# Two-block vision transformer: copies of q ahead of the splits, and a repeated product of ones in the last image

## The edit

In the second attention VectorE copies units 6 (of this image, at step 0) and 0 (of the next image, at step 2), both pieces of q, before `out_low` and, at step 0, before the normalisation `norm2`, instead of behind them. The low part of the feed-forward biases is made in the fourth image at step 3 instead of step 2. In the last image TensorE repeats a product of ones, 384 columns wide, whose result is not read: four times ahead of the transposes of the class rows at step 3, and eight times ahead of the last projection.

```diff
                 def ahead_of_last(b, c):
-                    if b == 3 and c == 2:
+                    if b == 3 and c == 3:
                         dve.wait_ge(f["b_high"], 1)
...
+                        if c == 0:
+                            even_unit(b, slot, 6)
+                        if c == 2 and not last:
+                            even_unit(b + 1, 1 - slot, 0)
                         if c:
                             out_low(b, slot, c - 1)
                         elif not first:
...
                             norm2(b + 1, 1 - slot)
                         if c == 1 and not first:
                             residual(b - 1)
-                        if c == 0:
-                            even_unit(b, slot, 6)
-                        if c == 2 and not last:
-                            even_unit(b + 1, 1 - slot, 0)
                         turned_even(b, c, first)
...
+                def repeat_ones(times):
+
+                    for _ in range(times):
+                        nc.tensor.matmul(bank[2][:, 0:3 * P], onesr[:, 0:P], onesr[:, 0:3 * P], start=True, stop=True)
...
                         if last and c == 3:
                             pe.wait_ge(s["smax"], H1 * B)
+                            pe.wait_ge(f["bias"], 1)
+                            repeat_ones(4)
                             pe.wait_ge(f["xc"], 1)
...
                 per_image(image)
+                repeat_ones(8)
                 pe.wait_ge(s["h_done"], B - 1)
                 project(B - 1, (B - 1) % 2)
```

## What the kernel has to compute

```python
q = x @ Wq                                  # 8 heads of 64
k, v = jnp.split(x @ Wkv, 2, axis=-1)
sim = jnp.einsum('bhid,bhjd->bhij', to_heads(q) * scale, to_heads(k))
sim = sim + bias                            # by relative position
sim = jnp.where(causal_mask, -jnp.finfo(sim.dtype).max, sim)
attn = jax.nn.softmax(sim, axis=-1)
out = jnp.einsum('bhij,bhjd->bhid', attn, to_heads(v))
return out.transpose(0, 2, 1, 3).reshape(b, n, h * d) @ Wo + bo
```

## Baseline

| | |
|---|---|
| time, median of 3 runs | 682.46 us (681.98 to 684.86) |
| profiled execution, its time | 685.15 us |
| profiled execution, its span | 683.3 us |
| TensorE busy | 615.5 us (90%) |
| VectorE busy | 489.7 us (72%) |
| ScalarE busy | 323.7 us (47%) |
| granted TensorE clock, mean | 0.965 of full speed |

### Profiler output for the unedited kernel

The page is one execution under the profiler, slowest core; times in us unless marked ns, Lnnn a source line. Parts: engine busy times, 40 slices in busy tenths (PEclk is TensorE's granted clock), DMA queues, the critical chain, the costliest instruction groups (busy, mean ns, idle before and its releaser), DMA issues. The chain is left out here.

```text
span 683.3 us, 11398 instructions
## 1 busy us (share of the span) xinstructions
PE 615.5 (90%) x3836; PEld 498.1 (73%) x3836; DVE 489.7 (72%) x1483; ACT 323.7 (47%) x748; POOL 170.9 (25%) x177
## 2 busy tenths in 40 slices
PE   0868999999869999999987999989999879999997
PEld 0426677776549899999855777767777667888785
DVE  4686887776525555555567888788788859998786
ACT  0322443343235455555514565555555646566462
POOL 2222132233315455554646110120011100000000
PEclk9967999999779999999989999999999999999999
DMA  8008600000159455554423000000000000000001
GB/s 283 25 0 285 219 1 17 16 17 24 40 199 213 145 164 164 163 161 146 155 61 103 17 1 17 17 16 1 17 1 1 1 1 0 1 32 0 32 1 62
DMA packets 34555, 48.20 MB, mean 71 GB/s; under 512 B 3994, under 2 KB 26892, under 8 KB 34376
## 3 DMA queue, kind: packets, MB, share of 16 engines
q1 hardware_dynamic: 32904, 43.34, 20.2%
q0 software_dynamic: 1600, 4.21, 2.0%
HBM read 35.90 MB, written 9.52 MB: 66 GB/s over the span
## 5 line engine op out<-in xcount | busy, mean ns | idle before, releaser
L1953 ACT ACTIVATE prob<-sx,low 128x129 f32<-128x129 f32 (+1 forms) x128 | 56.8, 446 | 41.2 <-DVE low L1768 41.2
L1439 ACT ACTIVATE hraw<-kvbank,b1t 128x324 f32<-128x324 f32 x64 | 34.1, 532 | 52.3 <-PE kvbank L231 44.3
L229 PE MATMUL vkbank<-w2h,htl 128*108 128x256 f32 x192 | 54.3, 283 | 0.0
L231 PE MATMUL vkbank<-w2h,hth 128*108 128x256 f32 x192 | 53.8, 280 | 0.0
L230 PE MATMUL vkbank<-w2l,hth 128*108 128x256 f32 x192 | 53.8, 280 | 0.0
L224 POOL TENSOR_TENSOR w1l<-w,w1h 128x2048 fp32r<-128x2048 f32 x7 | 32.3, 4618 | 69.5 <-ACT w1h L221 69.5
L1768 DVE CUSTOM_DVE_ANT_0 sx<-bank,toeplitz 128x129 f32<-128x129 f32 (+1 forms) x128 | 38.3, 355 | 15.5 <-PE bank L2061 15.5
L229 PE MATMUL kvbank<-xeh,w1l 128*128 128x324 f32 x128 | 42.8, 334 | 2.8 <-ACT hraw L1439 2.0
L2354 ACT ACTIVATE hq<-kvbank,shift 128x512 f32<-128x512 f32 x32 | 22.0, 687 | 44.2 <-PE kvbank L231 43.1
L231 PE MATMUL kvbank<-xeh,w1h 128*128 128x324 f32 x128 | 40.3, 315 | 0.0
L230 PE MATMUL kvbank<-xel,w1h 128*128 128x324 f32 x128 | 40.2, 314 | 0.0
(11 more groups left out here) (491 smaller groups left out, 1926.5 us busy)
## 6 DMA issues: line engine op xcount, KB each, us to landing
w<-in_L_ffn_W SPq DMA_DIRECT2D x16, 1024.0 KB, 8.8
xe<-expert_in SPq DMA_DIRECT2D x8, 324.0 KB
expert_in<-zrow SPq DMA_DIRECT2D x10, 256.0 KB
w<-in_x SPq DMA_DIRECT2D x2, 1024.0 KB, 7.4
xrow<-hrow SPq DMA_DIRECT2D x4, 512.0 KB
w<-in_L_ffn_w SPq DMA_DIRECT2D x2, 1024.0 KB, 7.4
vcls<-class_v SPq DMA_DIRECT2D x8, 256.0 KB, 3.4
out<-xrow SPq DMA_DIRECT2D x8, 256.0 KB
```

Source lines behind the costliest of these rows:

```text
L229: nc.tensor.matmul(to, wl, xh, start=start, stop=False)
L231: return nc.tensor.matmul(to, wh, xh, start=False, stop=stop)
L1439: nc.scalar.activation(hraw[:, m % RING, :], kvbank[:, m % 2, 0:MT * MR], ACT.Gelu, bias=b1t[:, bass.ds(e * KF + m, 1)]).then_inc(s["gelu" ...
L1953: ins = nc.scalar.activation(prob[:, h, at:at + n], sx[i][:, at:at + n], ACT.Exp, bias=low[:, i, t:t + 1], scale=-1.0, accum_out=total[slo ...
```

## A guess before measuring

The prediction took TensorE, nearly without gaps, and a chain through VectorE and ScalarE from image to image as the bound. Savings of 3.5 + 1.0 + 1.5 = 6.0 us, less 0.5 us, gave 677.0 us, likely 674.0 to 680.0.

## Measured

The kernel needs nearly the same time, 0.48% less.

The changed kernel takes 679.13 us (median of 9 runs, 677.51 to 680.19), the kernel before 682.12 us (9 runs beside it, 680.11 to 684.86). The ratio is 0.9952, with a 95% interval of 0.9934 to 0.9970: about 3.0 us less, just under half a per cent (0.48 by the ratio). The profiled execution took 679.45 us, its span is 677.6 us.

The account below looks back on a forecast made before the run.

Parts of the forecast that it names:

- the band that was given 0.15: For the whole kernel: a time within 0.5% of the kernel before, chance 0.15.
- Fifteen places with 0.23 us each, 3.5 us for the copies: Second attention, eight places at step 0, seven at step 2: earlier copies of q end TensorE's wait, saving 3.5 us.
- the new limit: At those places: the weighted sum also needs ScalarE's copy, with 0.14 us allowed from release to start, leaving 0.23 us.
- 1.0 us for the low part of the biases: Fourth image: one step later, the 1.48 us subtraction falls mostly into VectorE's idle time ahead of scores, saving 1.0 us.
- 1.5 us for the last projection at full clock: Last image: repeats keep clock 1.00, projection takes 1.7 instead of 3.40 us; 0.2 us charged, net 1.5 us.
- the estimate: Last image: eight repeats cost about 1.1 us, from 19 products of 256 columns in 3.40 us at half clock.
- 0.5 us for new waits: Whole kernel: 0.5 us taken off the summed saving for waits that form anew.
- The way to slower, by a clock that falls in the gap ahead of the repeats: Last image: repeats and projection at half clock, over 1 us more; with VectorE's delays about 684 us; slower, chance 0.03.
- The other half of that way: Second attention: VectorE waits for q's products ahead of split and normalisations, delaying transposes by some 0.1 us per step.

## Review

### Why the prediction was right in direction and nearly twice too large

The forecast was 677.0 us, 5.5 us less; measured were 679.13 us, 3.0 us less (ratio 0.9952, 0.9934 to 0.9970). The time lies in the range of 674 to 680 us, near its upper end. The saving of 0.48% lies just outside what the forecast called likely (over 0.5%, chance 0.82) and in the band that was given 0.15; its interval, 0.30 to 0.66%, reaches over both.

The change has three parts: VectorE copies two pieces of q earlier ("copies"), it makes the low part of the biases one step later ("low part"), and TensorE repeats a product of ones in the last image ("repeats"). A step is one value of `c`, two heads of an image.

The main cause of the 3.0 us is that the steps of the second attention are shorter: from the first group of scores to the last the trace shows 182.30 instead of 185.30 us. Two parts make this. With the copies left out of the change this length is 184.13 us, so they give 1.8 us; with the low part moved alone it is 184.08 instead of 185.30 us, so that gives 1.2 us. With the repeats alone it is 185.12 us, with copies and low part but no repeats 182.45 us. The last image adds 1.33 us in the two profiled executions; whether the medians hold it is open, since the interval of the ratio allows a saving of 2.0 to 4.5 us, and so both 3.0 and 4.33 us.

Point by point:

- *Fifteen places with 0.23 us each, 3.5 us for the copies.* The size per place was right (0.23 us at step 0, 0.26 us at step 2), and so was the new limit, ScalarE's copy of the turned probabilities. The number of places that pay was wrong: this is the step of the forecast that failed most. In the last image step 0 gained nothing (5.60 us in both). In six images the gain of step 2 was given back by step 3 (5.59 to 5.86 us), since VectorE's own list took 5.42 us from scores to scores before and 5.41 us after. When 1.1 us of VectorE's work (taking in a row tile of a later image) was shifted out of that way, step 3 took 5.55 us, which shows the cause. The shift did not pay as a whole (681.76 us): VectorE's normalisation in step 0 became longer (1.30 instead of 0.73 us). The forecast followed TensorE's wait to the next release on TensorE and did not ask when VectorE would be there for the next scores. The copies paid 1.8 us.
- *1.0 us for the low part of the biases.* Right: 1.2 us. The two steps around it fell from 12.56 to 11.34 us when it was moved alone.
- *1.5 us for the last projection at full clock.* In the two profiled executions this is nearly right: 14.87 to 13.54 us from the last scores to the feed-forward part, 1.33 us. The projection and what follows it up to the feed-forward part took 4.23 instead of 5.81 us, and the projection began 0.25 us later. The eight repeats took 1.50 us from their first to the projection's first product (544.84 to 546.34), not 1.1 us: three of the 19 products that the estimate counts in 3.40 us had begun ahead of that stretch (550.75, 550.87 and 550.99 us). That hardly moved the sum, since most of the repeats lie in idle time. The medians do not show the gain: with the repeats alone the kernel took 682.08 us against 682.42 (ratio 0.9995, 0.9978 to 1.0011), which neither shows nor excludes 1.33 us. The forecast had the clock's fall from one execution and charged it to all; how often it comes is open. In the profiles it is in all four kernels without the repeats (before, copies, low part, and both), and in one of the five with them.
- *0.5 us for new waits.* The loss at step 3 is of this kind, but three times as large (six times 0.27 us, 1.6 us).
- *The way to slower, by a clock that falls in the gap ahead of the repeats.* It is in one profile of five, with low part and repeats and without the copies: the last image took 14.47 instead of 13.54 us. With the whole change the profiled execution has no such fall. The other half of that way, VectorE waiting for q's products ahead of its split and normalisations, did not come: in the rows of the copies (503.14 us, for one) VectorE was not idle ahead of them.

Alone, the two parts that shorten the steps gave nothing that the times show: the copies 682.40 us and the low part 682.93 us, against 682.42 us. Together, still without the repeats, they gave 681.01 against 682.97 us (0.33%, interval 0.18 to 0.49%), and with the repeats 0.48% (0.30 to 0.66%). The traces show where a part alone can lose its gain. With the copies alone, and the wait behind the low part still there, the clock fell at that wait (a step of 8.27 us instead of 7.24), and with copies and repeats again (8.57 us); the later low part takes this wait away. With the low part alone the clock fell for longer in the last image than before, and that image took 16.39 us; with copies and low part but no repeats the clock was at 0.50 from 543.94 to 554.20 us, and the last image took 16.41 us. So the repeats may matter more with the other parts than alone. That the shorter steps caused the longer falls, by shifting the gaps, is not shown: each is of one execution. The executions of the copies alone and of the low part alone do have lower mean clocks (median 0.965 of 12 each, against 0.969 of 35 before). The Trainium skill, page "TensorE: Matmul & The Clock Gate", section "What's actually happening", says that the slow clock is the default and activity releases it, and that for one and the same kernel the number of slow matmuls changes from run to run. The runs agree with the second: 35 executions of the kernel before had mean clocks from 0.962 to 0.974, and the one with the lowest took 686.2 us, the two with the highest 680.0 and 680.9 us.

The profiled spans differ by 5.7 us and the medians by 3.0 us. Of the 5.7 us, 3.0 are the steps and 1.33 the last image; 1.35 us lie ahead of the attention, where nothing was changed (its first scores start at 356.08 and 354.73 us, and between 353.13 and 356.19 us in the other kernels). In that stretch the clock was low for some 3.4 us longer in the profile before: the fall that begins near 49 us lasted about 10.2 us before and 6.8 us after. Not settled is how often the clock falls in the last image of the kernel before, since the records of the other executions give only the mean clock.

### What to carry to other kernels

When a wait of one engine is taken away, follow the gain around the loop: it stays only if every engine that the next step needs is also early, and the interval between two like instructions on the other engine (here 5.42 us on VectorE, of which it waited 0.18 us) tells that ahead of the change. Before a fall of the clock in one profile is put into a forecast at its full price, ask whether other executions have it: one profile says where the clock fell once, and the mean clock of the others says how long it was low, but not where. Where the clock falls now here and now there, as in these nine profiles, a gain of a microsecond can be lost to it, so parts must be judged together as well as alone.

### What the runs showed of the hardware

The clock fell after gaps that are short by themselves: in the kernel with the copies alone it went from 1.00 to 0.50 at 454.35 us, 0.72 us after the end of a single wait of 1.81 us, while in the profiled execution of the kernel before the like wait of 1.58 us left it at 1.00. The length of the gap alone does not decide: in the last image a wait of 2.27 us left the clock at 1.00 with the whole change, and within one of 2.28 us it fell when the copies were left out. Once fallen, it stayed low for 3.4 us in some executions (before, for one) and for 10.3 us in others (the low part alone, for one), in the last image alike. Eight products of ones took 1.66 us on TensorE and cost 0.25 us: the last projection began 2.30 us after the last weighted sum (544.04 to 546.34), before 2.05 us (548.39 to 550.44); the four ahead of the class rows' transposes moved nothing, since from the weighted sum of step 2 to that of step 3 it was 3.00 us in both (541.04 to 544.04, and 545.39 to 548.39).
